# A graph step and 64 experts in one kernel: the flag count goes ahead of the second adjacency products, and expert outputs are scattered expert by expert

## The chip, the cores and the metric

The kernel runs on one core of one Trainium2 chip. The metric is the device time of one execution in microseconds. The core has a matmul engine (PE), a vector engine (DVE), an activation engine (ACT), a general engine (POOL) and one that only issues transfers (SP). Each works through its own instructions in order, and semaphores tie them together. ACT, SP and POOL also start DMA transfers; indirect ones, whose rows go to or come from places in a table, only POOL.

## The reference

```python
x = x + gnn(layernorm(x), adj)                 # x: 1354 x 128, adj: 1354 x 1354
x = x + ffn(layernorm(x))

def gnn(X, S, ...):
    R = rows of (S + I) divided by their sums
    Xf = Xa = X; Z = 0
    for n in range(2):
        probs = softmax((Xa @ W1.T @ W2.T) @ (Xa @ W3.T).T)
        A = the largest probs of each row whose sum before them is < 0.9, rescaled to sum 1
        Xf = R @ Xf
        Xa = A @ Xa
        Z = Z + Xf @ U1[n].T + Xa @ U2[n].T
    return layernorm(X + Z) * ln_g + ln_b

def ffn(x):                                    # 64 experts, 128 -> 256 -> 128, top 2
    gates = softmax of the two largest of x @ Wr + br
    out = sum over both experts e of gate_e * (relu(x @ W1[e] + b1[e]) @ W2[e] + b2[e])
```

## The kernel before

**Tiles.** The 1354 rows are T = 11 tiles of 128 partitions (the last has 74). `adj` stays in SBUF transposed; `probs` holds the attention rows, `cand` the largest 8 of each chunk of a row.

**One attention step** (n = 0, 1) has these pieces, each a helper:

- `logits` (PE) fills one of two PSUM sets of three banks, in turn; `claim_set` makes PE wait until what stood there two turns before has been read. The order of turns is the list `set_order`.
- `maxima` (DVE) takes the candidates out of the set, `exps` (ACT) reads the set and makes the exponentials.
- The tiles are cut in two parts (`PARTS`). For each part DVE runs `open_bracket`, several rounds of `bisect`, then `pick` (the 8 or 16 largest below the bracket) and `find_cut`, which calls `read_cut` (a scan and a chain of small operations: the smallest kept probability, the kept mass, and a flag for rows that are not settled). Every dependent DVE operation stands behind a drain (`settle`).
- `count_opens` (PE) sums the flags over the partitions with one small matmul. `read_opens` (DVE) copies the sums, and `settle_opens` loads them into a register, jumps over the code that settles flagged rows by longer search (`retry_row`), and makes the scales of the part.
- `mask` (n = 0), or `mark` and `mask_marked` (n = 1), clears what isn't kept. PE transposes a kept tile (`kept_transposed`), ACT copies it (`kept_copy`), PE multiplies it with the values (`attention`), ACT scales and copies the result (`attention_copy`).

In PE's program of the second step the order is: U2 products, all 11 second adjacency products (`adj_product(1, i)`), flag count, kept tiles. PE's small outputs share two PSUM banks in turn (`out_order`, `claim_out`).

**Sums.** h is collected from three kinds of parts (U2 products, second adjacency products, second attention). ACT writes each part to a ring of four buffers (`parts_of`), POOL adds it. Before its first add POOL must scale `a1` by the inverted row sums and add it to `g`, two large operations that wait for DVE's `V.reciprocal` of the row sums; the second adjacency products wait for them too.

**Experts.** DVE ranks each token within its expert. The slot of a token is expert x 96 + rank. POOL sends each of 11 tiles twice with an indirect DMA to `slot_x` in DRAM; ACT's queue loads the slots in four groups of 16 experts to `xg`, PE transposes them. SP streams the weights in 16 pieces of 1 MB through a ring of 8. PE runs both layers of expert after expert, ACT the relu, DVE copies each output to `ysb`, which has two halves of 8 experts. POOL stores each half to `slot_y`, and after the last one gathers both outputs of every token with 22 indirect DMAs; DVE adds them with their gates and SP stores the result:

```python
for i in range(T):
    for k in range(2):
        gp.indirect_dma_start(out=yg[k][:, i, :], out_offset=None, in_=slot_y,
                              in_offset=bass.IndirectOffsetOnAxis(ap=slot_i[:, k, i:i + 1], axis=0),
                              bounds_check=E * CAP - 1, oob_is_err=False).then_inc(s_yg[i], 16)
```

If an expert has more than 96 tokens, further rounds follow (`each_round`); with these inputs one round is enough.

## Time and profile before

| | |
|---|---|
| median of 3 runs | 565.37 us (564.39 to 567.27) |
| profiled execution: its time, its span | 566.26 us, 564.6 us |
| PE busy (matmul) | 335.6 us, 59% of the span |
| DVE busy | 327.5 us, 58% |
| ACT busy | 146.0 us, 26% |
| POOL busy | 77.1 us, 14% |
| mean granted PE clock | 0.786 of full speed |

The time of an execution is a little more than the span from its first to its last instruction. No engine is busy for the whole span: the stages have different owners, so a shared mean says little, and a stage must be read by itself. "Idle before" in a row of the timeline is the time that the engine stood before that instruction, and the name behind it is what ended it; "issue" is time in which it waited for nothing that the profile shows. A matmul of this kernel is two passes in the trace, so a product of 11 matmuls counts 22.

### The profile page before, as it was taken

The numbers are of one execution on the slowest core, as the hardware profiler recorded it, in microseconds if no ns is written. First come the engines' busy times: TensorE is split into PE (matmuls) and PEld (weight loads), VectorE is DVE, ScalarE is ACT, GpSimd is POOL, SyncE is SP. The second block draws the span as 40 slices with busy tenths as digits, with TensorE's granted clock in tenths as the row PEclk, the third lists the DMA queues.
The fourth block names the chain that finished last, engine by engine and source line by source line (L and its number), as shares of the span: only waits on it lengthen the run. The fifth ranks groups of instructions, "written<-read, shape, count | busy, mean of one in ns | idle before, by whom it ended". The sixth has DMA issues, their size and how long they took to land. (4 is left out here: it accounts for less than half of the span.)

```text
span 564.6 us, 7150 instructions
## 1 busy us (share of the span) xinstructions
PE 335.6 (59%) x2092; PEld 276.0 (49%) x2092; DVE 327.5 (58%) x1547; ACT 146.0 (26%) x349; POOL 77.1 (14%) x103
## 2 busy tenths in 40 slices
PE   1895429998994663299057049631252699999000
PEld 1452119994762452199057049631141489898000
DVE  4567967706989999900499989367620433232121
ACT  2363303542341123121022023310000035555000
POOL 0030000000000000621001001000375001110572
PEclk9998758999997885599678568855655779999555
DMA  9930000000000000000950000000033918922222
GB/s 304 411 134 2 1 2 2 3 1 0 2 1 2 1 1 1 1 1 1 348 225 0 1 2 1 7 0 2 15 101 99 181 73 288 303 77 55 58 52 69
DMA packets 18983, 39.86 MB, mean 71 GB/s; under 512 B 1784, under 2 KB 13318, under 8 KB 16888
## 3 DMA queue, kind: packets, MB, share of 16 engines
q1 hardware_dynamic: 10040, 29.95, 14.4%
q0 software_dynamic: 2304, 5.92, 3.6%
q10 hardware_dynamic: 6592, 3.46, 3.2%
q8 instruction: 18, 0.29, 0.2%
q14 instruction: 29, 0.24, 0.1%
HBM read 31.01 MB, written 8.43 MB: 70 GB/s over the span
## 5 line engine op out<-in xcount | busy, mean ns | idle before, releaser
L1012 DVE MAX8 cand<-psum 128x8 f32<-128x25 f32 (+3 forms) x715 | 79.1, 191 | 9.7 <-PE psum L447 9.1
L447 PE MATMUL psum<-t_a,t_q 128*128 128x512 f32 x132 | 61.8, 612 | 24.6 <-ACT probs L654 24.2
L482 PE MATMUL psum<-cs,probs 128*128 128x128 f32 (+1 forms) x242 | 37.3, 315 | 37.7 <-DVE probs L1112 27.4
L469 PEld LDWEIGHTS psum<-g,adj 128*128 128x128 f32 (+3 forms) x484 | 56.8, 191 | 2.7 <-issue 1.3
L469 PE MATMUL psum<-g,adj 128*128 128x129 f32 (+6 forms) x484 | 56.8, 277 | 0.0
L793 ACT ACTIVATE adj<-psum,probs 128x96 f32<-128x96 f32 x128 | 36.6, 337 | 69.7 <-PE psum L617 68.9
L654 ACT ACTIVATE probs<-psum,negmax 128x1354 f32<-128x1354 f32 x22 | 30.6, 1390 | 92.0 <-DVE negmax L1014 91.9
L447 PEld LDWEIGHTS psum<-t_a,t_q 128*128 128x128 f32 x132 | 26.0, 208 | 55.4 <-issue 35.7
L482 PEld LDWEIGHTS psum<-cs,probs 128*128 128x128 f32 (+1 forms) x242 | 32.5, 162 | 39.2 <-DVE probs L1112 28.0
L697 ACT ACTIVATE p_t<-psum 128x1280 f32<-128x1280 f32 x22 | 27.2, 1238 | 81.1 <-PE psum L482 81.1
L1031 DVE SCALAR_TENSOR_TENSOR t_a<-cand,mid 128x432 bf16<-128x432 f32 (+1 forms) x88 | 41.9, 538 | 0.7
L626 PE MATMUL psum<-adj 128*96 128x128 f32 x224 | 37.7, 292 | 1.3 <-DVE t_q L1337 1.1
L617 PE MATMUL psum<-probs,adj 128*128 128x96 f32 x224 | 33.9, 277 | 0.9 <-DVE probs L1328 0.9
L617 PEld LDWEIGHTS psum<-probs,adj 128*128 128x128 f32 x224 | 30.6, 199 | 1.2 <-issue 1.2
L492 PE MATMUL psum<-g,p_t 128*128 128x128 f32 (+1 forms) x242 | 30.8, 288 | 0.0
L492 PEld LDWEIGHTS psum<-g,p_t 128*128 128x128 f32 (+1 forms) x242 | 30.2, 206 | 0.1
L380 POOL TENSOR_TENSOR a<-a,rinv 128x1408 f32<-128x1408 f32 x1 | 2.5, 2537 | 193.5 <-DVEq L1181 193.5
L492 PE MATMUL psum<-f,p_t 128*128 128x128 f32 (+1 forms) x242 | 28.9, 277 | 0.0
L626 PEld LDWEIGHTS psum<-adj 128*96 128x96 f32 x224 | 26.7, 166 | 4.5 <-ACT adj L793 2.0
L403 POOL DMA_INDIRECT slot_x<-f,cand x22 | 22.2, 1011 | 48.0 <-issue 48.0
L492 PEld LDWEIGHTS psum<-f,p_t 128*128 128x128 f32 (+1 forms) x242 | 28.2, 194 | 0.0
L1343 DVE SCALAR_TENSOR_TENSOR a<-g,cand,a 128x128 f32<-128x128 f32 x22 | 7.8, 352 | 28.3 <-DMA g<-slot_y,cand 27.5
(186 smaller groups left out, 461.8 us busy)
## 6 DMA issues: line engine op xcount, KB each, us to landing
adj<-in_ew SPq DMA_DIRECT2D x14, 1024.0 KB, 7.6
adj<-in_adj_t SPq DMA_DIRECT2D x1, 6770.0 KB
slot_x<-p_t SPq DMA_DIRECT2D x1, 3072.0 KB, 31.8
probs<-slot_x ACTq DMA_DIRECT2D x4, 768.0 KB, 11.0
p_t<-in_ew SPq DMA_DIRECT2D x2, 1024.0 KB, 6.2
slot_y<-t_a POOLq DMA_DIRECT2D x4, 384.0 KB, 4.2
slot_y<-t_q POOLq DMA_DIRECT2D x4, 384.0 KB, 5.6
g<-in_x SPq DMA_DIRECT2D x1, 704.0 KB, 4.8
```

The costliest lines, as they stand in the source:

```text
L403: gp.indirect_dma_start(out=slot_x, out_offset=bass.IndirectOffsetOnAxis(ap=slot_i[:, k, i:i + 1], axis=0), in_=xn[:, i, :], in_offset=Non ...
L447: last = nc.tensor.matmul(ob[:, c0:c0 + w], t_q[:, i * P:(i + 1) * P], t_a[:, c0:c0 + w], start=True, stop=True)
L469: last = nc.tensor.matmul(ob[0:m, 0:D + 1 - n], adj[0:rows(c), c, i * P:i * P + m], v[0:rows(c), c, :], start=(c == 0), stop=(c == T - 1))
L482: last = nc.tensor.transpose(ob[0:rows(c), c * P:(c + 1) * P], probs[:, i, c * P:c * P + rows(c)], ident)
L492: last = nc.tensor.matmul(ob[:, 0:D], p_t[0:rows(c), j % 2, c, :], v[0:rows(c), c, :], start=(c == 0), stop=(c == T - 1))
L617: last = nc.tensor.matmul(psum[:, 2 + e % 2, c * CAP:(c + 1) * CAP], rw1[q % RING][:, e % QUAD, c * P:(c + 1) * P], xgt[:, e, :], start=Tr ...
L626: last = nc.tensor.matmul(psum[0:CAP, 4 + e % 2, 0:D], hid[:, e % 2, c, 0:CAP], rw2[e // QUAD % RING][:, e % QUAD, c, :], start=(c == 0), ...
L654: nc.scalar.activation(probs[:, i, 0:N], set_of("l", n, i)[:, 0:N], ACT.Exp, bias=negmax[:, i:i + 1], accum_out=zsum[:, i:i + 1]).then_inc ...
L697: nc.scalar.activation(pt[:, 0:NP - P], ob[:, 0:NP - P], ACT.Copy)
L793: last = nc.scalar.activation(hid[:, s % 2, c, 0:CAP], psum[:, 2 + s % 2, c * CAP:(c + 1) * CAP], ACT.Relu, bias=eb1s[:, bass.ds(e * FC + ...
L1012: V.max(cand[:, i, 8 * c:8 * c + 8], ob[:, c * width:(N if c == last else (c + 1) * width)])
L1031: V.scalar_tensor_tensor(out=junk[n][:, i - a, :], in0=cand[:, i, 0:cands], scalar=now[:, i:i + 1], in1=cand[:, i, 0:cands], op0=ALU.is_ge ...
```

## The change

The first part of the first step gets 8 tiles, and its order on DVE, PE and ACT is written anew: the maxima of tiles 8, 9 and 10 come behind the cut of the first part, and masks 0 and 1 directly after it is settled. `read_cut` joins the flag operations into one chain and drops the count of equals for n = 0 (find_ties goes). In the second step the inverse of the row sums is taken between the two halves of `pick`, PE counts the first part's flags before the second adjacency products, and 8 of these are spread among the kept tiles. `part_turn` gives every part its place in the ring.

In the experts, slots are ordered rank first (rank x 64 + expert), and each slot has two more columns: a number that names the token and its first expert. From these DVE makes, for every slot, the row of `token_y` where its output belongs. POOL scatters each expert's 96 rows there with one indirect DMA as soon as they are in `ysb` (16 buffers, one semaphore each); rows of empty slots fall outside the bounds. At the end SP loads `token_y` in four pieces.

```diff
-PARTS = (((0, 7), (7, T)), ((0, 6), (6, T)))
+PARTS = (((0, 8), (8, T)), ((0, 6), (6, T)))
@@ PE, second step
-            for i in range(T):
+            count_opens(1, 0)
+            for i in range(3):
                 adj_product(1, i)
+            kept_transposed(1, 0)
+            kept_transposed(1, 1)
+            attention(1, 0)
+            adj_product(1, 3)
...
+            adj_product(1, 5)
+            adj_product(1, 6)
+            attention(1, 3)
+            for i in range(7, T):
+                adj_product(1, i)
             nc.tensor.drain().then_inc(s_y, HELD)
-            first_tiles(1)
+            count_opens(1, 1)
@@ DVE, first step
+            pick_first(0, 0)
+            find_cut(0, 0)
             maxima(0, 8)
-            bisect(0, 0, 2)
+            read_opens(0, 0)
             maxima(0, 9)
...
             settle_opens(0, 0)
             mask(0)
-            bisect(0, 1, 1)
             mask(1)
+            maxima(0, 10)
@@ DVE, second step
-            pick(1, 0)
+            pick_first(1, 0)
             dve.wait_ge(s_rc[0], T)
             V.reciprocal(rinv[:, 0:T - 1], rrow[:, 0:T - 1])
             V.reciprocal(rinv[0:LAST, T - 1:T], rrow[0:LAST, T - 1:T])
             V.drain().then_inc(s_rinv, 1)
+            pick_second(1, 0)
             find_cut(1, 0)
@@ ACT, load of the slots
-                                  slot_x[q * SLOTS * CAP:(q + 1) * SLOTS * CAP, :].rearrange("(e c) d -> c e d", c=CAP)).then_inc(s_xg[q], 16)
+                                  slot_x.rearrange("(c e) d -> c e d", c=CAP)[:, q * SLOTS:(q + 1) * SLOTS, :]).then_inc(s_xg[q], 16)
@@ POOL
-                for q in range(2 * GROUPS):
-                    held(gp, s_yf, r * E + (q + 1) * HALF + 2)
-                    gp.dma_start(slot_y[q * HALF * CAP:(q + 1) * HALF * CAP, :].rearrange("(e c) d -> c e d", c=CAP),
-                                 ysb[q % 2][0:CAP, :, :]).then_inc(s_ys, 16)
...
+                held(gp, s_dest, r + 1)
+                for e in range(E):
+                    held(gp, s_yf, r * E + e + 3)
+                    gp.indirect_dma_start(out=token_y, out_offset=bass.IndirectOffsetOnAxis(ap=dest_i[0:CAP, e:e + 1], axis=0),
+                                          in_=ysb[e % SLOTS // HALF][0:CAP, e % HALF, :], in_offset=None, bounds_check=2 * NP - 1, oob_is_err=False).then_inc(s_ys[e % SLOTS], 16)
+                for q in range(SLOTS):
+                    held(gp, s_ys[q], 16 * GROUPS * (r + 1))
             each_round(gp, body)
+            gp.sem_inc(s_all, 1)
@@ SP, after the rounds
+            sp.wait_ge(s_all, 1)
+            for b, (i, j) in enumerate(PIECES):
+                n = min(N - i * P, P)
+                sp.dma_start(yg[0:n, i:j, :, :], token_y[2 * i * P:2 * (i * P + n * (j - i)), :].rearrange("(t p k) d -> p t k d", p=n, k=2)).then_inc(s_yg[b], 16)
@@ DVE, destinations
+                V.tensor_tensor(first_k, xg[:, :, D + 1], iota[0:CAP, :], ALU.is_equal)
+                V.tensor_tensor(first_k, first_k, xg[:, :, D], ALU.add)
+                V.tensor_scalar(dest_i, first_k, -1.0, NOWHERE, ALU.mult, ALU.add).then_inc(s_dest, 1)
```

The program text shows what each engine meets in which order. First PE in the second attention step, before, from the U2 products (on `us`) on. Products on `g,adj` are the adjacency products, 11 rows of matmuls each; those on `flags` the count; those on `cs,probs` the transposes of a kept tile:

```order
L456 MATMUL psum<-us,t_a 128x256 x11
L469 MATMUL psum<-g,adj 128x128 x110
L469 MATMUL psum<-g,adj 74x128 x11
L476 MATMUL psum<-flags,cs 1x6
L482 MATMUL psum<-cs,probs 128x128 x10
L482 MATMUL psum<-cs,probs 74x128
```

The same place after the change, up to the third kept tile:

```order
L485 MATMUL psum<-us,t_a 128x256 x11
L505 MATMUL psum<-flags,cs 1x6
L498 MATMUL psum<-g,adj 128x128 x33
L511 MATMUL psum<-cs,probs 128x128 x10
L511 MATMUL psum<-cs,probs 74x128
L511 MATMUL psum<-cs,probs 128x128 x10
L511 MATMUL psum<-cs,probs 74x128
L521 MATMUL psum<-g,p_t 128x128 x11
L498 MATMUL psum<-g,adj 128x128 x11
L511 MATMUL psum<-cs,probs 128x128 x10
```

The count moved ahead of all second adjacency products, and only three of these stand before the first kept tile.

Now DVE in the first attention step, before, from the last operation on the first part's flags: the bracket of the second part, the copies of the counted flags (`opens_i`, `some`), a round of bisection, the register load of the count.

```order
L1076 TENSOR_TENSOR flags<-flags,lo 128x7
L1020 TENSOR_SCALAR target<-zsum 128x4
L1021 TENSOR_SCALAR mid<-zsum 128x4
L1022 TENSOR_REDUCE hidden<-cand 128x4
L1084 CAST opens_i<-psum 1x7
L1085 TENSOR_REDUCE some<-psum 1x1
L1087 CAST some_i<-some 1x1
L1031 SCALAR_TENSOR_TENSOR t_a,mass<-cand,mid 128x88 x4
```

The same place after, from the last operation on the flags to the register load (the MAX rows are `maxima` of tiles 8 and 9):

```order
L944 TENSOR_TENSOR flags<-flags,cut 128x8
L1049 MAX cand<-psum 128x8 x11
L1051 TENSOR_REDUCE negmax<-cand 128x1
L1114 CAST opens_i<-psum 1x8
L1115 TENSOR_REDUCE some<-psum 1x1
L1117 CAST some_i<-some 1x1
L1049 MAX cand<-psum 128x8 x11
L1051 TENSOR_REDUCE negmax<-cand 128x1
L1124 TENSOR_LOAD some_i
```

The maxima of tile 8 now stand between the flags and the read of their count, and those of tile 9 between that read and the register load.

## Rows read from the trace of the kernel before

**Rows 1.** Timeline, PE: start us, us, line op, count [idle before <-releaser].

```profile
43.77 2.54 PE L447 MATMUL psum<-t_a,t_q 128*128 128x512 f32 x6 [0.17 <-ACT probs L654]
...
72.25 0.20 PE L476 MATMUL psum<-flags,cs 128*1 128x7 f32 x2 [9.84 <-DVE flags L1076]
...
84.33 2.61 PE L482 MATMUL psum<-cs,probs 128*128 128x128 f32 x11 [0.81 <-DVE probs L1105]
```

**Rows 2.** Timeline, DVE, first attention step: same columns.

```profile
47.48 0.17 DVE L1020 TENSOR_SCALAR target<-zsum 128x7 f32<-128x7 f32 x1 [1.80 <-ACT cand L656]
...
50.57 2.22 DVE L1012 MAX8 cand<-psum 128x8 f32<-128x113 f32 x11
...
72.03 0.17 DVE L1076 TENSOR_TENSOR flags<-flags,lo 128x7 f32<-128x7 f32 x1
...
78.92 0.17 DVE L1100 SCALAR_TENSOR_TENSOR kept<-zsum,kept 128x7 f32<-128x7 f32 x1 [3.94 <-issue]
```

**Rows 3.** Timeline, PE, second attention step.

```profile
241.23 27.21 PE L469 MATMUL psum<-g,adj 128*128 128x128 f32 x242
...
285.00 4.51 PE L482 MATMUL psum<-cs,probs 128*128 128x128 f32 x22 [16.11 <-DVE probs L1112]
```

**Rows 4.** Timeline, DVE, second attention step.

```profile
223.16 0.09 DVE L1057 MATCH_VALUE_LOAD t_a<-win,t_a 128x8 f32 x1
...
230.37 2.75 DVE L888 TENSOR_TENSOR_SCAN prefix<-seg,win 128x102 f32<-128x102 f32 x1
...
268.93 0.15 DVE L1084 CAST opens_i<-psum 1x6 int32<-1x6 f32 x1 [27.40 <-PE psum L476]
...
279.75 0.17 DVE L1100 SCALAR_TENSOR_TENSOR kept<-zsum,kept 128x6 f32<-128x6 f32 x1 [6.37 <-issue]
...
292.11 1.56 DVE L1109 MATCH_REPLACE8 t_f<-equals,probs 128x1362 f32<-128x1362 f32 x1
```

**Rows 5.** Timeline, POOL, second attention step.

```profile
230.37 2.54 POOL L380 TENSOR_TENSOR a<-a,rinv 128x1408 f32<-128x1408 f32 x1 [193.51 <-DVEq L1181]
...
233.04 2.94 POOL L382 TENSOR_TENSOR g<-g,a 128x1408 f32<-128x1408 f32 x1
...
235.94 3.07 POOL L386 TENSOR_TENSOR f<-f,parts_of 128x128 f32<-128x128 f32 x7
...
292.45 0.45 POOL L386 TENSOR_TENSOR a<-f,parts_of 128x128 f32<-128x128 f32 x1 [23.08 <-ACT parts_of L708]
```

**Rows 6.** Windows: PE, PEld, DVE, ACT, POOL busy us, PEclk, DMA share, GB/s.

```profile
268.90:285.00 16.10, 0.00 (x0) 0.00 (x1) 9.14 (x27) 0.00 (x0) 0.45 (x1) 0.59 0.96 374
```

**Rows 7.** Timeline, PE and DVE: the expert inputs are transposed.

```profile
440.39 0.85 PE L606 MATMUL psum<-cs,probs 96*128 96x96 f32 x8 [0.56 <-DMA probs<-slot_x]
...
453.70 1.20 DVE L1328 COPY probs<-psum 128x384 f32<-128x384 f32 x2 [0.35 <-PE psum L606]
```

**Rows 8.** Source lines, POOL: duration ns min/median/max, first and last start.

```profile
L403 POOL DMA_INDIRECT slot_x<-f,cand x22: 971/972/1467, 404.2 to 431.9; - x22
...
L408 POOL DMA_DIRECT2D slot_y<-t_a x4: 776/776/865, 466.9 to 514.5; - x4
...
L415 POOL DMA_INDIRECT g<-slot_y,cand x22: 992/997/1093, 527.0 to 554.4; - x22
```

**Rows 9.** Timeline, DVE: first and last expert output copied.

```profile
458.33 0.29 DVE L1337 COPY t_a<-psum 96x128 f32<-96x128 f32 x1 [3.43 <-PE psum L626]
...
521.37 0.29 DVE L1337 COPY t_q<-psum 96x128 f32<-96x128 f32 x1 [0.72 <-PE psum L626]
```

**Rows 10.** Timeline, POOL, DVE, SP: last gather, last sum, result stored.

```profile
554.40 1.00 POOL L415 DMA_INDIRECT g<-slot_y,cand  x1 [0.30 <-issue]
...
556.96 0.78 DVE L1343 SCALAR_TENSOR_TENSOR a<-g,cand,a 128x128 f32<-128x128 f32 x2 [1.66 <-DMA g<-slot_y,cand]
...
559.10 0.40 SPq L364 DMA_DIRECT2D out<-a  x1
```

**Rows 11.** Page, part 6: a load by SP, KB, us to landing.

```profile
g<-in_x SPq DMA_DIRECT2D x1, 704.0 KB, 4.8
```

More of the change, by code:

```diff
@@ L106, in build @@
         done = sb("done", [P, T, top_w])
+        rest = sb("rest", [P, T, top_w + 2])
+        hidden = rest[:, :, top_w]
         work = sb("work", [P, T, top_w])
@@ L205, in build @@
         gexp = small(T)
+        first_k = small(E)[0:CAP, :]
+        dest_i = small(E, dt=I32)[0:CAP, :]
         most = small(1)
@@ L754, in _ @@
                 u2_copy(i)
-            for i in range(T):
+            for i in range(3):
                 second_copy(i)
-            first_tiles(1)
+            kept_copy(1, 0)
+            kept_copy(1, 1)
+            attention_copy(1, 0)
+            second_copy(3)
+            kept_copy(1, 2)
+            attention_copy(1, 1)
+            second_copy(4)
+            kept_copy(1, 3)
+            attention_copy(1, 2)
+            second_copy(5)
+            second_copy(6)
+            attention_copy(1, 3)
+            for i in range(7, T):
+                second_copy(i)
+            kept_copy(1, 4)
+            kept_copy(1, 5)
+            attention_copy(1, 4)
             for i in range(6, T):
@@ L1001, in retry_row @@
                 settle()
[L1002 to L1003 removed]
+                if n == 1:
+                    list_equals(one, 1)
+                    settle()
                 with dve.If(any_flag(i) > 0):
@@ L1043, in bisect, with pick_first @@
                 settle()
-            def pick(n, part):
+            def pick_first(n, part):
                 a, b = PARTS[n][part]
@@ L1194, in _ @@
             bisect(1, 1, 4)
-            pick(1, 1)
+            pick_first(1, 1)
+            pick_second(1, 1)
             find_cut(1, 1)
@@ L1300, in first_sum @@
                 V.drain().then_inc(s_yf, 2)
-                for k in range(2):
-                    V.memset(yg[k], 0.0)
             def body(r):
-                if not isinstance(r, int):
-                    for k in range(2):
-                        V.memset(yg[k], 0.0)
                 for k in range(2):
@@ L1314, in body @@
                     V.tensor_scalar(ok2[:, k, :], rank[:, k, :], float(CAP), None, ALU.is_lt)
-                    V.tensor_tensor(slot[:, k, :], base[:, k, :], rank[:, k, :], ALU.add)
+                    V.scalar_tensor_tensor(out=slot[:, k, :], in0=rank[:, k, :], scalar=float(E), in1=base[:, k, :], op0=ALU.mult, op1=ALU.add)
                     settle()
@@ L1337, in group @@
                         V.tensor_copy(ysb[s // HALF][0:CAP, s % HALF, :], psum[0:CAP, 4 + s % 2, 0:D]).then_inc(s_yf, 1)
-                with dve.Fori(0, GROUPS) as g:
-                    group(g)
-                for i in range(T):
-                    dve.wait_ge(s_yg[i], (r + 1) * (2 * 16))
-                    for k in range(2):
-                        V.scalar_tensor_tensor(out=acc[:, i, :], in0=yg[k][:, i, :], scalar=gate[:, k, i:i + 1], in1=acc[:, i, :], op0=ALU.mult, op1=ALU.add)
-                        settle()
-            each_round(dve, body)
+                for q in range(GROUPS):
+                    group(q)
+            each_round(dve, body)
+            for i in range(T):
+                for b, piece in enumerate(PIECES):
+                    if piece[0] == i:
+                        dve.wait_ge(s_yg[b], 16)
+                for k in range(2):
+                    V.scalar_tensor_tensor(out=acc[:, i, :], in0=yg[:, i, k, :], scalar=gate[:, k, i:i + 1], in1=acc[:, i, :], op0=ALU.mult, op1=ALU.add)
+                    settle()
             V.drain().then_inc(s_acc, 1)
```

317 lines of the change are left out of this document (156 added, 161 removed).

## The prediction

> **What bounds the kernel now.** I read the windows by stage first, then the timeline of each engine where two engines leave gaps opposite each other, then the durations by source line.
>
> The program is a chain of stages with a different owner each. Near the end of the second attention step two engines take turns where they could work side by side. PE runs the second adjacency products, 242 matmul passes in 27.21 us, 2.47 us for each of 11 tiles [rows 3]. DVE stands for 27.40 us over the same stretch, waiting for a sum that PE makes in 0.2 us but that is queued behind those products [rows 4]. When DVE then works, PE stands for 16.11 us before the first kept tile [rows 3]. This is the largest hole in the trace, and it lies on the path: all that DVE does next (more bisection, the cut, the masks) and all of the expert part follows it.
>
> In the expert part the owner changes. The inputs come in and are transposed from 440.39 to 454.90 [rows 7]. PE then makes the 64 experts; DVE copies the first output at 458.33 and the last at 521.37, so 63 steps take 63.04 us, 1.00 each [rows 9]. After that PE is done and POOL is the bound: 22 gathers, 1.30 us from start to start (1.00 busy, 0.30 before the next), the last at 554.40, landed at 556.96, result stored from 559.10 [rows 8, 10].
>
> **The change part by part.** Times are on the clock of the profiled execution before (566.26 us, of which 564.6 are span); its terms are added up at the end.
>
> *First attention step, +2 us.* The first part grows from 7 to 8 tiles, and the maxima of tiles 8, 9 and 10 move behind its cut. DVE's work from 47.48 to the flags at 72.2 holds four maxima of 2.4 us and 15.1 of other work [rows 2]. After: the eighth tile's logits are on PE at 43.77 for 2.54 us [rows 1], its maxima end at 48.7, its exponential lets the bracket start at 50.6 (the same 1.8 us later as now), and the work is 15.1 + 1.1 for one more tile - 1.8 for the five fewer dependent steps of the cut: flags at 65.0. But PE can reach the flag count only behind the logits of tile 10, and these need the bank of tile 8, whose maxima now come after the flags: 65.0 + 2.4 maxima + 1.6 exponential + 2.5 logits + 0.2 count = 71.8. DVE, whose next instruction reads that count, stands some 4.4 us. Then 0.6 to read it, maxima of tile 9 (2.4), and the register load and jump over the retry code that now cost 3.9 [rows 2] and 0.3: first mask from 79.2, as today (79.28). The second kept tile is late instead: PE's transpose of it needs tile 10's bank, read only after the maxima of tile 10, which now stand behind two masks: 79.2 + 3.1 + 2.4 + 1.7 = 86.4 against 84.33 [rows 1]. From there PE is busy almost without a break to the end of the step. So +2.1, and the later waits about cancel; bounds 0 and +5.
>
> *Reciprocals ahead of the second pick, and the count ahead of the products, -31 us.* The row sums' inverses move from 230.0 to 223.2, the place of the match-replace round [rows 4]. POOL's two large operations, 2.54 and 2.94 us [rows 5], start 6.9 us earlier, and so does everything that waits for them: the U2 products that PE had to stop (POOL empties their buffers) end at 241.23 - 6.9 = 234.4 [rows 3]. DVE's scan took 2.75 us while POOL's first operation ran, to its end within 0.2 us, so it was locked out [rows 4, 5]; a match-replace that overlapped a POOL add took 1.56 and the add 0.45 [rows 4, 5], what both take alone. So the pick stays as fast and the cut is no longer blocked: DVE's 11.2 us from 230.37 to 241.53 (268.93 - 27.40) become 11.2 - 5.5 + 0.4 left for small adds = 6.1, to 236.5. PE has the count by 234.4 + 0.3. DVE reads it at 236.5 instead of 268.93: -32.4.
>
> The rule of the Trainium skill for this is in SBUF — State Buffer, section "SBUF: two separate sides": one port pair is locked for a whole instruction by either side, against POOL only when the DVE operation has two SBUF inputs or a two-port mode. By that rule too match-replace is free and the scan is not; were all DVE work locked out, 5.5 us would come back, as the rival below.
>
> The 27 us of products do not vanish: they fill PE's holes. From 236.5 on DVE repeats its old schedule 32.4 us earlier, so the first mask pair lets PE start at 252.6. PE must then do 8 products and 4 attentions at 2.47 and 4 transposes at 1.3 (half of the 2.61 that one took at the slow clock [rows 1]), plus 2 us for a slow start, 37 us: 290. DVE needs the second count at 329.7 - 32.4 = 297. So 7 us are spare and the products cost nothing; with cold matmuls at twice the price this cover is gone (a rival). Two small terms: 8 adds of POOL, 0.45 each [rows 5], now fall into DVE's busy time, bounds 0 and 4, taken 1.5; and the jump over the retry code cost 6.37 us at 279.75 while the weights filled the DMA engines (0.96 share, 374 GB/s) [rows 4, 6] against 3.94 [rows 2]. The weights now start some 20 us later, so that jump gets about 2.4 cheaper and the last one dearer by as much: 0, bounds -4 and +4. Together -32.4 + 1.5 = -31.
>
> *Expert inputs in rank order, -4 us.* The four loads had 512-byte pieces; a quarter took 3.6 us with its transposes (14.5 / 4) [rows 7]. Now each partition reads 8,320 bytes in one piece. At the 374 GB/s of the weights [rows 6] a quarter takes 2.1, less than its transposes: 2.2 at the pace of two 0.6 us copies, 3.1 at PE's slow clock. So 8.8 to 12.4 instead of 14.5; taken -3.8. The three operations for the destinations lie beside the first expert, the two extra columns beside PE's ranks: 0. The 22 sends stay as they are.
>
> *Scatter per expert, -5.5 us.* Gone are the eight stores and 22 gathers; 64 scatters of 96 rows come on POOL. No row shows 96. A 128-row scatter takes 0.97 busy, a store of 768 pieces 0.78 [rows 8]; in proportion to rows it would be 0.73. With the 0.30 between two, a scatter costs 1.03 to 1.30; I take 1.22, nearer the 128-row scatter, since the cheap store shows a floor that does not shrink with rows. The wait in front of each is free when already met (the cadence of 1.28 holds across one in the sends). PE makes an expert in 1.00, so POOL becomes the bound, and 16 buffers are enough that it doesn't hold PE back (0.22 x 64 = 14). First scatter 458.7 - 3.8 = 454.9; last 454.9 + 63 x 1.22 = 531.8; landed + 2.2 = 534.0; end of round on POOL + 1.4; load by SP + 4.4 (a 704 KB load takes 4.8 [rows 11]) = 539.8; 11 tiles of sums at 0.86 = 549.3; stored from 549.8 against 559.10 [rows 10]: -9.3 including the -3.8.
>
> Sum: + 2.1 - 31 - 9.3 = -38.2; 566.3 - 38.2 = 528.1. The profiled execution lies 0.9 above the median of the runs, so **527 us**.
>
> **Rivals.**
> *Cheap scatters:* at 1.03 PE and POOL finish together; 63 x 0.19 = 12 less, 515. For it: 768 pieces cost only 0.78. Against: a fixed part. 0.17.
> *The products come back:* PE's clock falls between its short bursts (it is 0.59 in the idle window [rows 6]), 8 products and 4 attentions cost up to 2.47 more each, 30 us, of which 7 are covered; half of it gives 12, 539. Against: the first products start right behind the U2 products, as they do now. 0.12.
> *Port lock holds for the pick too:* +5.5, 533; or the first step loses 5: 530. 0.12, inside the range.
> *Scatters do not overlap (the other side):* each waits for the landing of the one before, 2.2 + 0.3 = 2.5 us; + 63 x 1.28 = 81, 608. It decides from 1.22 + 38 / 63 = 1.82 us a scatter. Against: the sends run at 1.28 with landings of 2.2. 0.03.
> The Trainium skill speaks for that side, in DMA: Bandwidth & Descriptors, "Rules for kernel authors": coalesce small transfers, below 64 KB mostly overhead is paid; its fit of 2.0 us and bytes at 436 GB/s, one after another, would be an estimated 2.1 us for 48 KB and a slower kernel. The sends' cadence in the trace contradicts it as an issue cost.
>
> **How the numbers follow.** The forecast has 0.56 with 519 to 535. Range for 8 in 10: half of the cheap-scatter case below (511) and the returning products above (539). Slower holds the 0.03, same 0.02 (0.5% is about what a measurement of this kernel can tell), faster the rest.
>
> **What would show it.** DVE's wait for the count at 268.93 shrinks below 1 us, PE's first second-step mask wait stands near 253, a new DVE wait of 4 us stands in the first step, scatters stand 1.2 apart on POOL with no gap, and PE ends 10 us or more before POOL. Wrong, if scatters cost over 1.3, if DVE waits for the second count, or if retry rows run.

## The result and the profile after

| | kernel before | changed kernel |
|---|---|---|
| median of the runs, us | 566.32 (4 runs, 564.39 to 567.73) | 535.40 (4 runs, 534.54 to 535.70) |
| profiled execution, us (span) | 566.26 (564.6) | 535.70 (533.8) |

The ratio is 0.9454, with a 95% interval of 0.9420 to 0.9488: 30.9 us less. The forecast was 527, its range 511 to 539. The direction and the two large mechanisms came as forecast; 8.4 us less were gained than I had said, and the rest of this document is about where they went. The time lies inside the stated range, but 0.4 us outside the 519 to 535 that the forecast itself had a chance for.

From the page after: the busy times of the engines (in us, with the number of instructions), and three DMA queues (packets, MB, share). ScalarE's queue (q10) needs 832 packets where the kernel before needed 6,592, and the software queue (q0) moves 2.81 MB where it moved 5.92. The last two, of the kind "instruction", matter further below.

```profile
PE 338.0 (63%) x2092; PEld 279.1 (52%) x2092; DVE 318.3 (60%) x1538; ACT 145.6 (27%) x349; POOL 108.3 (20%) x137
...
q10 hardware_dynamic: 832, 3.51, 2.6%
...
q8 instruction: 19, 0.31, 0.2%
q14 instruction: 34, 0.28, 0.2%
```

Timeline of PE after: start and length in us, source line, shapes, and in brackets the idle time before it with what ended it. The count of the second step (L505 at 240.26) now stands ahead of the products, and the first kept tile is at 256.38 where it was at 285.00 [rows 3]. In the first step tile 10's logits took 4.88 us, twice the 2.54 of [rows 1], and the second kept tile came at 88.57 and not at 84.33. The last row is PE's last expert product.

```profile
69.32 4.88 PE L476 MATMUL psum<-t_a,t_q 128*128 128x512 f32 x6 [16.14 <-ACT probs L695]
...
88.57 2.58 PE L511 MATMUL psum<-cs,probs 128*128 128x128 f32 x11 [2.91 <-DVE probs L1135]
90.94 4.36 PE L521 MATMUL psum<-f,p_t 128*128 128x128 f32 x22
...
133.00 1.88 PE L467 MATMUL psum<-t_a,mix 128*128 128x512 f32 x4
...
235.60 4.73 PE L485 MATMUL psum<-us,t_a 128*128 128x256 f32 x10 [6.33 <-ACT parts_of L719]
240.26 0.20 PE L505 MATMUL psum<-flags,cs 128*1 128x6 f32 x2
240.96 9.43 PE L498 MATMUL psum<-g,adj 128*128 128x128 f32 x66 [0.50 <-ACT parts_of L719]
256.38 4.96 PE L511 MATMUL psum<-cs,probs 128*128 128x128 f32 x22 [6.00 <-DVE probs L1142]
...
295.76 0.19 PE L505 MATMUL psum<-flags,cs 128*1 128x5 f32 x2 [1.81 <-DVE flags L950]
...
313.35 2.61 PE L511 MATMUL psum<-cs,probs 128*128 128x128 f32 x11 [4.54 <-DVE probs L1142]
...
492.08 0.68 PE L667 MATMUL psum<-p_t,adj 128*96 128x128 f32 x4 [0.32 <-ACT adj L831]
```

Timeline of DVE after. The read of the count (L1114) waits for nothing at 241.52, where it stood for 27.40 us at 268.93 [rows 4], but the same line waits 6.61 us in the first step. The scan took 0.53 where it took 2.75 [rows 4]. Two idle times put down to "issue" are the register loads with the jumps over the retry code, 4.63 and 4.60; "jump" stands for both together from here on.

```profile
74.37 0.15 DVE L1114 CAST opens_i<-psum 1x8 int32<-1x8 f32 x1 [6.61 <-PE psum L505]
...
232.18 0.60 DVE L1097 MATCH_REPLACE8 t_f<-win,t_f 128x432 f32<-128x432 f32 x1
...
236.08 0.53 DVE L927 TENSOR_TENSOR_SCAN prefix<-seg,win 128x102 f32<-128x102 f32 x1
236.68 0.29 DVE L929 TENSOR_TENSOR done<-prefix,target 128x96 f32<-128x96 f32 x1
...
241.52 0.15 DVE L1114 CAST opens_i<-psum 1x6 int32<-1x6 f32 x1
...
250.60 0.17 DVE L1130 SCALAR_TENSOR_TENSOR kept<-zsum,kept 128x6 f32<-128x6 f32 x1 [4.63 <-issue]
...
308.08 0.17 DVE L1130 SCALAR_TENSOR_TENSOR kept<-zsum,kept 128x5 f32<-128x5 f32 x1 [4.60 <-issue]
...
426.47 1.20 DVE L1357 COPY probs<-psum 128x384 f32<-128x384 f32 x2 [0.36 <-PE psum L647]
...
519.18 9.29 DVE L1381 SCALAR_TENSOR_TENSOR a<-g,cand,a 128x128 f32<-128x128 f32 x22 [25.38 <-DMA g<-token_y]
```

Timeline of POOL after: its two large operations in the second step, and the first and the last scatter. 63 steps take 77.32 us.

```profile
229.20 2.54 POOL L392 TENSOR_TENSOR a<-a,rinv 128x1408 f32<-128x1408 f32 x1 [192.75 <-DVEq L1211]
231.89 2.94 POOL L394 TENSOR_TENSOR g<-g,a 128x1408 f32<-128x1408 f32 x1
...
432.29 0.92 POOL L440 DMA_INDIRECT token_y<-t_a,cand  x1 [24.39 <-DVE t_a L1372]
...
509.61 0.92 POOL L440 DMA_INDIRECT token_y<-t_q,cand  x1 [0.30 <-DMA token_y<-t_q,cand]
```

A window after (length, busy us of PE, PEld, DVE, ACT and POOL, granted clock, DMA share, GB/s): the weights load while DVE jumps from 303.48 to 308.08.

```profile
295.50:313.00 17.50, 7.60 (x46) 7.25 (x46) 12.15 (x20) 3.16 (x5) 0.45 (x1) 0.71 1.01 397
```

Timeline of SP after: the load of all outputs, and the store of the result, which was at 559.10 [rows 10].

```profile
515.19 1.88 SPq L374 DMA_DIRECT2D g<-token_y  x4
528.58 0.39 SPq L376 DMA_DIRECT2D out<-a  x1
```

Read side by side on the profiled executions: the first send went from 404.19 to 379.26 us (-24.9), and the time from there to the store from 154.91 to 149.32 (-5.6). That is the whole 30.5.

### The profile page after: what moved, and what is told of

It is laid out like the page before. It is cut to its first block and busy times, and to the rows that moved or that the text cites. A ratio compares the mean times of both kernels' runs of the same rounds, so it can differ in the third digit from the quotient of the medians.

```text
span 533.8 us, 7244 instructions
## 1 busy us (share of the span) xinstructions
PE 338.0 (63%) x2092; PEld 279.1 (52%) x2092; DVE 318.3 (60%) x1538; ACT 145.6 (27%) x349; POOL 108.3 (20%) x137
## 3 DMA queue, kind: packets, MB, share of 16 engines
q0 software_dynamic: 2752, 2.81, 1.7%
## 5 line engine op out<-in xcount | busy, mean ns | idle before, releaser
L498 PEld LDWEIGHTS psum<-g,adj 128*128 128x128 f32 (+3 forms) x484 | 58.9, 196 | 2.8 <-issue 1.4
L498 PE MATMUL psum<-g,adj 128*128 128x129 f32 (+6 forms) x484 | 59.2, 283 | 0.5 <-ACT parts_of L719 0.5
L831 ACT ACTIVATE adj<-psum,probs 128x96 f32<-128x96 f32 x128 | 36.7, 337 | 66.0 <-PE psum L658 65.4
L511 PEld LDWEIGHTS psum<-cs,probs 128*128 128x128 f32 (+1 forms) x242 | 33.5, 166 | 30.5 <-DVE probs L1142 16.9
L440 POOL DMA_INDIRECT token_y<-t_a,cand x32 | 29.4, 918 | 34.2 <-DVE t_a L1372 26.0
L440 POOL DMA_INDIRECT token_y<-t_q,cand x32 | 29.3, 916 | 9.7 <-issue 5.5
L521 PE MATMUL psum<-f,p_t 128*128 128x128 f32 (+1 forms) x242 | 30.4, 285 | 0.0
L521 PEld LDWEIGHTS psum<-f,p_t 128*128 128x128 f32 (+1 forms) x242 | 29.7, 202 | 0.0
L521 PE MATMUL psum<-g,p_t 128*128 128x128 f32 (+1 forms) x242 | 29.4, 279 | 0.0
L521 PEld LDWEIGHTS psum<-g,p_t 128*128 128x128 f32 (+1 forms) x242 | 28.9, 198 | 0.1
## 6 DMA issues: line engine op xcount, KB each, us to landing
slot_x<-p_t SPq DMA_DIRECT2D x1, 3120.0 KB, 32.1
```

The lines of the kernel that those rows point to most:

```text
L440: gp.indirect_dma_start(out=token_y, out_offset=bass.IndirectOffsetOnAxis(ap=dest_i[0:CAP, e:e + 1], axis=0), in_=ysb[e % SLOTS // HALF][0 ...
L498: last = nc.tensor.matmul(ob[0:m, 0:D + 1 - n], adj[0:rows(c), c, i * P:i * P + m], v[0:rows(c), c, :], start=(c == 0), stop=(c == T - 1))
L511: last = nc.tensor.transpose(ob[0:rows(c), c * P:(c + 1) * P], probs[:, i, c * P:c * P + rows(c)], ident)
L521: last = nc.tensor.matmul(ob[:, 0:D], p_t[0:rows(c), j % 2, c, :], v[0:rows(c), c, :], start=(c == 0), stop=(c == T - 1))
L831: last = nc.scalar.activation(hid[:, s % 2, c, 0:CAP], psum[:, 2 + s % 2, c * CAP:(c + 1) * CAP], ACT.Relu, bias=eb1s[:, bass.ds(e * FC + ...
```

## The experiments

Each kernel was timed beside the kernel before on the same chip, and the ratio is to that; the last column is ratio times 566.32, so that rows of different chips can be compared with each other and with the changed kernel's 535.4.

| run | median, us | ratio (95% interval) | ratio x 566.32 |
|---|---|---|---|
| attention part alone | 541.11 | 0.9563 (0.9540 to 0.9586) | 541.6 |
| expert part alone | 561.31 | 0.9918 (0.9895 to 0.9942) | 561.7 |
| first step's count early | 529.44 | 0.9349 (0.9333 to 0.9366) | 529.5 |
| first step as before | 530.17 | 0.9361 (0.9342 to 0.9379) | 530.1 |
| inverses late | 541.66 | 0.9568 (0.9538 to 0.9597) | 541.9 |
| products in one block | 532.89 | 0.9414 (0.9388 to 0.9440) | 533.1 |
| final load not behind POOL's jump | 532.49 | 0.9405 (0.9378 to 0.9432) | 532.6 |
| weights behind the jump | 532.20 | 0.9404 (0.9373 to 0.9435) | 532.6 |
| one dummy matmul | 535.61 | 0.9459 (0.9426 to 0.9491) | 535.7 |
| combined | 521.26 | 0.9213 (0.9185 to 0.9241) | 521.8 |

Of the kernel that scattered 64 rows there is one run, 536.85 us.

### The two parts apart

The first kernel takes from the diff all that concerns attention, the second all that concerns slots, scatters and the final load.

> The kernel before with the attention part of the change alone: step 0 with 8 + 3 tiles, the shorter cut, reciprocals ahead of the second pick, count ahead of the second products, products spread. Expert part as before. Theory (the two parts add up): the last attention sum of the second step ends 25.8 us earlier and the first send 24.9 earlier, as in the changed kernel, and nothing of it is lost later: 566.3 - 24.9 = 541.4 us, ratio 0.956. Rival (the expert part takes some back, since the weights start to load about 20 us later and PE could then wait for them at the first experts): a wait for DMA at the first experts, 545 or more.

> The kernel before with the expert part of the change alone: slots rank first, one scatter per expert, one load of all outputs in token order. Attention as before. Theory: 5.6 us less from the first send to the store, as in the changed kernel: 566.3 - 5.6 = 560.7, ratio 0.990; scatters 1.22 us apart, end of round 3.5. Rival (a part of the 5.6 hangs on when the weights load, which the attention part moves): inputs loaded at another pace than a quarter each 3.1 us, and a result more than 1 us away from 560.7.

Measured: 541.11 and 561.31, that is -25.3 and -5.1 against their runs of before; their sum of 30.4 stands against 30.9 for both. The parts add up, as far as intervals of 1 to 2 us on each can tell. In the attention kernel no wait for a DMA stands before PE's first expert products, so the later loading of the weights is hidden there, as it is in the changed kernel.

### The first step: 5.7 us lost where 2.1 were forecast

The theory was that the count of the flags, queued on PE behind tile 10's logits, is what delays DVE, and with it the banks of the kept tiles. The first edit moves that one line:

```
             for i in range(1, T):
+                if i == T - 1:
+                    count_opens(0, 0)
                 logits(0, i)
                 ...
-            count_opens(0, 0)
             kept_transposed(0, 0)
```

> The changed kernel with one line moved: in the first step PE counts the flags ahead of tile 10's logits instead of behind them. Theory (the 5.7 us that the first step lost are the count queued behind the late logits, at the slow clock, and the kept tiles' banks behind them): DVE's wait of 6.61 us for the count falls below 0.5, the first two masks and tile 10's maxima move up by about 6, PE's first attention starts near 85 instead of 90.94, the second step's first query product comes near 127.5 instead of 133.0: 535.4 - 5.5 = 530. Rival (PE is the bound of this step from the first kept tile on, and its slow clock and not the wait costs the time; the order of the rest costs it too): the wait moves to another place, 534 to 535.

The second edit puts the whole first step back (on DVE; PE and ACT accordingly):

```
-            for i in range(8):
+            for i in range(7):
                 maxima(0, i)
             open_bracket(0, 0)
-            for k in range(STEPS_OF_CUT[0]):
-                bisect(0, 0, k)
-            pick_first(0, 0)
-            find_cut(0, 0)
-            maxima(0, 8)
-            read_opens(0, 0)
-            maxima(0, 9)
-            settle_opens(0, 0)
...
+            bisect(0, 0, 0)
+            maxima(0, 7)
+            bisect(0, 0, 1)
+            maxima(0, 8)
+            bisect(0, 0, 2)
+            maxima(0, 9)
+            pick_first(0, 0)
+            maxima(0, 10)
+            find_cut(0, 0)
```

> The changed kernel with the first attention step in the order of the kernel before on PE, ACT and DVE (7 + 4 tiles, maxima of tiles 7 to 10 between the bisections); the shorter cut stays. Theory (the new order of the first step is what loses 5.7 us): first query product of the second step at 127.3 or, with the shorter cut of two parts on the path (some 1 us each), up to 2 earlier; 535.4 - 5.7 = 529.7, down to 528. Rival (the loss is in the shared code, such as the cut or the retry code's jump, and not in the order): 535.

Measured 529.44 and 530.17: the order of the first step, and in it this one line, held the loss. Timeline of PE with the count early:

```profile
65.49 0.20 PE L505 MATMUL psum<-flags,cs 128*1 128x8 f32 x2 [12.24 <-DVE flags L945]
69.38 4.88 PE L476 MATMUL psum<-t_a,t_q 128*128 128x512 f32 x6 [3.69 <-ACT probs L696]
...
84.29 4.31 PE L521 MATMUL psum<-f,p_t 128*128 128x128 f32 x22
...
126.31 1.88 PE L467 MATMUL psum<-t_a,mix 128*128 128x512 f32 x4
```

The count is at 65.49 and tile 10's logits still take 4.88, but nobody waits for them any more: DVE's 6.61 us are gone, the first attention is at 84.29 (90.94 before the edit), and the second step's first query product at 126.31 (133.00). With that line moved the eight-tile first part costs no more than the old order (the two intervals overlap, and the old order has its first query product at 126.02). The rival, a PE that is the bound anyway, falls: PE moved up by as much as DVE.

### The inverses of the row sums

```
             pick_first(1, 0)
-            dve.wait_ge(s_rc[0], T)
-            V.reciprocal(rinv[:, 0:T - 1], rrow[:, 0:T - 1])
-            V.reciprocal(rinv[0:LAST, T - 1:T], rrow[0:LAST, T - 1:T])
-            V.drain().then_inc(s_rinv, 1)
             pick_second(1, 0)
+            dve.wait_ge(s_rc[0], T)
+            ...
             find_cut(1, 0)
```

> The changed kernel with the inverses of the row sums moved back behind the second pick of the first part; the count stays ahead of the products. Theory (the early inverses are worth something because POOL's two large operations then overlap the match-replace round, which they do not block, and not the cut, which they do, and because PE restarts the U2 products earlier): POOL's operations start 6.8 us later, the scan takes 2.75 again instead of 0.53, U2 restarts at 242.4 instead of 235.6, the count is on PE at 247 and read by DVE near 247 instead of 241.5: 535.4 + 5.5 = 541. Rival (the count ahead of the products gives all of it, the place of the inverses nothing): 535.4.

Measured 541.66, 6.3 us more than the changed kernel where 5.5 were expected (this execution came to the pick 0.9 us earlier than the changed kernel's, so its count is read 5.6 us later and not the 4.7 between 241.52 and 246.24). Timeline of DVE, and of POOL's two operations in the same kernel:

```profile
230.90 0.59 DVE L1097 MATCH_REPLACE8 t_f<-win,t_f 128x432 f32<-128x432 f32 x1
...
235.15 2.75 DVE L927 TENSOR_TENSOR_SCAN prefix<-seg,win 128x102 f32<-128x102 f32 x1
237.98 2.90 DVE L929 TENSOR_TENSOR done<-prefix,target 128x96 f32<-128x96 f32 x1
...
246.24 0.15 DVE L1114 CAST opens_i<-psum 1x6 int32<-1x6 f32 x1 [0.59 <-PE psum L505]
```

```profile
235.14 2.54 POOL L392 TENSOR_TENSOR a<-a,rinv 128x1408 f32<-128x1408 f32 x1 [198.57 <-DVEq L1212]
237.83 2.94 POOL L394 TENSOR_TENSOR g<-g,a 128x1408 f32<-128x1408 f32 x1
```

The scan ends with POOL's first operation, the first comparison (L929, 2.90 us against 0.29 in the changed kernel) with its second, within 0.3 us: DVE stands still in both. The match-replaces run here without POOL and take 0.59; beside POOL's large operations, in the changed kernel, they took 0.59 to 0.60 (its row at 232.18). The place of the inverses is thus worth some 6 of the 33 us that the count's read moved up, and the count ahead of the products the rest. Two things hang on that place, and they are of nearly one size here: DVE's own blocked cut, and the U2 products, which restart 6 us later (at 241.56) and hold PE's count back. DVE waits only 0.59 for that count, so removing one of the two alone would have brought little; no run does so. That the scan and the comparison stand still beside POOL is also what the Trainium skill says (SBUF — State Buffer, "SBUF: two separate sides"): whichever side starts first holds the shared port pair for a whole instruction, and a DVE operation takes part in it in a two-port mode, or with two SBUF inputs against a POOL operation that reads SBUF. The trace agrees: both have two, and wait. The match-replace's row names two tiles as well and it was not held; by the rule it would have to read only one of them (a MATCH_VALUE_LOAD stands before each), which no run here tests.

### The spreading of the products, and the weights

The change does not only count first, it also spreads the 11 products between the first kept tiles. The next kernel keeps the count first and puts the products back into one block (PE's part is shown, ACT and POOL follow the same order):

```
             count_opens(1, 0)
-            for i in range(3):
+            for i in range(T):
                 adj_product(1, i)
             kept_transposed(1, 0)
             kept_transposed(1, 1)
             attention(1, 0)
-            adj_product(1, 3)
             kept_transposed(1, 2)
             ...
-            for i in range(7, T):
-                adj_product(1, i)
             nc.tensor.drain().then_inc(s_y, HELD)
```

> The changed kernel with the second adjacency products in one block of 11 behind the count, instead of spread between the first kept tiles and attentions; PE, ACT and POOL in the same new order. Theory (the count ahead of the products is what counts; from the count read at 241.5 to the second count's flags at 295.5 PE has 54 us for some 37 us of work, in whatever order): PE ends the products near 267.7 and the four attentions near 284, DVE waits for nothing, 535.4 within 1. Rival (without the spreading the products hold back the kept tiles, whose copies and banks hold back the rest): PE not through when the second flags come, a wait of DVE at the second count, 538 or more.

Measured 532.89: both were wrong, the block is 2.5 us faster. PE does as the theory said (products from 239.67 for 27.21, the fourth attention done at 282, then 13 us of idle time). What differs comes later:

```profile
304.77 0.17 DVE L1109 SCALAR_TENSOR_TENSOR kept<-zsum,kept 128x5 f32<-128x5 f32 x1 [1.86 <-issue]
```

```profile
285.00:300.00 15.00, 0.19 (x2) 0.09 (x2) 13.57 (x38) 0.00 (x0) 0.00 (x0) 0.55 1.01 424
300.00:306.00 6.00, 5.03 (x31) 4.74 (x32) 3.81 (x9) 2.54 (x4) 0.00 (x0) 0.70 0.20 81
```

DVE's jump over the retry code takes 1.86 us and not 4.60. The drain by which PE lets SP load the expert weights stands behind the last product in the changed kernel, which is at 294, and in this one behind the fourth attention, at 282. So here the weights' traffic (424 GB/s up to 300) is nearly over at the jump, while in the changed kernel it lasts from 295.5 to 313, over the jump. Whether that is the cause is told by a kernel that keeps the spreading and moves only that drain:

```
-            nc.tensor.drain().then_inc(s_y, HELD)
             count_opens(1, 1)
             kept_transposed(1, 4)
             kept_transposed(1, 5)
             attention(1, 4)
+            nc.tensor.drain().then_inc(s_y, HELD)
```

> The changed kernel with one line moved: PE lets SP start the expert weights' loads behind the fifth attention of the second step (about 309 us) instead of behind the last adjacency product (294); the products stay spread. Theory (the block version was 2.5 us faster because of when the weights load and not because of PE's order: in the changed kernel they fill the DMA engines from 295.5 to 313 while DVE jumps over the retry code at 303.4 to 308.1, and the jump takes 4.60 instead of 1.86): the second jump takes 1.9, PE's wait at 313.35 shrinks by 2.7, and 535.4 - 2.6 = 532.8. Rival (the spreading itself costs it, by more switches between kinds of matmuls or a slower clock): 535.

Measured 532.20, and the lines are:

```profile
305.34 0.16 DVE L1130 SCALAR_TENSOR_TENSOR kept<-zsum,kept 128x5 f32<-128x5 f32 x1 [2.18 <-issue]
```

```profile
309.05 3.56 SPq L365 DMA_DIRECT2D adj<-in_ew  x7
```

The weights start at 309.05, the jump takes 2.18, and 3.2 us are back (2.8 by the ratios), a little more than the 2.6 expected. So the spreading of the products is worth nothing in itself, and cost some 2.5 us by moving a transfer onto a jump. The other kernels say the same: this last jump takes 4.43 to 4.77 us in all eight whose weights load over it, and 1.84 to 2.18 in the five where they don't (the kernel before, the expert part alone, one block, weights behind the jump, combined).

Why the jump waits can be seen in the DMA queues of the kind "instruction". Below, q14 (packets, MB, share) in a window inside the jump: of the changed kernel at 305.9 to 306.4, and of the kernel with the weights moved at 303.45 to 303.9. Between the start of the jump (303.48 and 303.16) and these windows q14 has no packet.

```profile
q14 instruction: 1, 0.01, 5.0%
```

```profile
q14 instruction: 1, 0.01, 4.3%
```

This one packet of 8 KB starts 2.6 us after the start of the jump in the changed kernel and 0.3 after it in the other, and the jump ends 2.0 and 1.8 us after the packet's start. All 13 kernels have such a packet in this jump: 2.5 to 2.8 us after its start with the weights in the queues, 0.04 to 0.34 without, and each time the jump ends 1.8 to 2.0 later. What grows is thus the time until the packet comes. (A q8 packet of 16 KB falls into the jump too in the eight slow ones, 1.7 to 1.9 us after its start, and none in the five quick ones; the jump's end doesn't follow it as closely, 2.5 to 3.1 later.) That it is the code behind the jump is not shown, as the trace doesn't name a packet's content. The Trainium skill says the same of the mechanism (Runtime: NRT & Kernel Launch, "Instruction fetch mechanics"): a taken branch whose target is outside the engine's two pages of code forces a DMA fetch of the target page before execution goes on. The trace agrees with it in the part that it can show: a packet on an instruction queue inside each jump, and an end that moves with it.

### The scatters

```
-   ap=dest_i[0:CAP, e:e + 1] ... in_=ysb[...][0:CAP, e % HALF, :]
+   ap=dest_i[0:64, e:e + 1]  ... in_=ysb[...][0:64, e % HALF, :]
```

> The changed kernel with each scatter sending 64 rows instead of 96: rows 64 to 95 of every expert's output are left out, and the output buffer is filled with zeros near the start. It gives the slope of POOL's cost over rows. Theory (the cost is nearly all fixed, as 0.97 at 128 rows and 0.92 at 96 say: 0.0016 us a row): 0.87 us busy, 1.17 apart, last scatter 3 us earlier, near 532. Rival (in proportion to rows): 0.61 busy, 0.91 apart, so that PE at 1.00 is the bound, near 521.

Measured 0.91 us busy and 1.21 apart, and the time is 536.85, none of it gained. One of its rows:

```profile
511.01 0.91 POOL L441 DMA_INDIRECT token_y<-t_q,cand  x1 [0.30 <-DMA token_y<-t_q,cand]
```

64, 96 and 128 rows take 0.91, 0.92 and 0.97 (the last from [rows 8]). Both expectations were too low: the slope between 96 and 128 rows does not go on below 96. (The first scatter came at 433.75, 1.5 us later than in the changed kernel, which is about the whole difference.) The cost of a scatter here is that of the instruction, and not of its rows. In the changed kernel PE's last expert product ends at 492.76, 17 us before the last of POOL's scatters starts.

### The end of the round

```
-            each_round(sp, body)
-            sp.wait_ge(s_all, 1)
+            each_round(sp, body, lambda: sp.wait_ge(s_all, 1))
+            for q in range(SLOTS):
+                sp.wait_ge(s_ys[q], 16 * GROUPS)
...
-            each_round(gp, body)
-            gp.sem_inc(s_all, 1)
+            each_round(gp, body, lambda: gp.sem_inc(s_all, 1))
```

(The function given is called only where there is more than one round.)

> The changed kernel with the load of all outputs started by the scatters' own semaphores, for which SP waits, instead of by POOL after its end of round (the waits and the jump over the code of further rounds). Theory (the end of round lies on the path: 3.5 us from the last landing to the load's issue where I had 1.4, 2.47 of it POOL's jump): SP issues the load within 0.7 us of the landing, 535.4 - 2.8 = 532.6. Rival (SP has the same jump, or its own issue time shows instead, since the load needs the last landing anyway): 535.

Measured 532.49. The load is issued at 512.81, 2.17 after the last scatter started at 510.64, where it was 5.58 after it (515.19 against 509.61):

```profile
512.81 1.88 SPq L377 DMA_DIRECT2D g<-token_y  x4
```

In the changed kernel the chain that ended last has the last scatter's landing, and behind it POOL's jump (start us, us, what):

```profile
509.61 2.10 DMA token_y<-t_q,cand
...
512.68 2.47 issue
```

So 3.4 us of the changed kernel's end were POOL's waits and its jump; SP has no such time in front of its load. The median moved by 2.9.

### The expert inputs

```
-                stay_awake(4)
+                stay_awake(1)
```

> The changed kernel with one dummy matmul (two passes) instead of four ahead of the expert inputs' transposes. Theory (the inputs are bound by their loads, 3.1 us a quarter, and the dummies, 6.31 us from 409.25 on, only hide the first quarter's load): PE starts the first quarter earlier, waits for DMA at each of the others, and the last input copy still ends near 427.7: 535.4 within 0.6. Rival (the dummies bind the start and so the end): up to 2 us less; second rival (without them PE's clock is low in the transposes and the first experts): 1 to 3 us more, the first scatter later than 432.3.

Measured 535.61. Timeline of PE:

```profile
408.28 1.83 PE L452 MATMUL psum<-cs 128*128 128x448 f32 x2 [14.80 <-DMA slot_x<-f,cand]
413.68 12.42 PE L647 MATMUL psum<-cs,probs 96*128 96x96 f32 x64 [3.57 <-DMA probs<-slot_x]
```

The first quarter is landed 5.4 us after the last send's landing, where the dummies end after 6.1; PE starts earlier and all the same the last input copy ends 18.42 us after the dummies' start in both kernels. The reason isn't the one I gave: PE does not wait for the later quarters at all here. Its granted clock is at the lower level (0.50 from 413.6 to 427), 64 transposes run in one piece of 12.42 us, 3.1 a quarter, and the loads keep just that pace: with the dummies PE has the higher clock part of the time and waits for the second and the third quarter instead (0.57 us to 418.12, 0.94 to 421.26, 3.1 apart). The two limits are of one size, and taking one away shows the other. My expectation was right in the time and wrong in what PE would wait for; the low clock that the second rival named did come, and cost nothing.

### All that helped, together

> The changed kernel with all that helped: the first step's count ahead of tile 10's logits, tile 10's maxima ahead of the second mask (the second kept tile's transpose waited for the bank that they free), the second products in one block with the weights' loads behind four attentions, the final load started by the scatters' semaphores. Theory (these lie on the path one behind the other and add up): 535.4 - 6.0 - 1.4 - 2.5 - 2.9 = 522.6. Rival (the earlier first step moves PE into a slower clock, or the second jump meets the weights again): 525 or more.

The edit beyond those shown is one line: tile 10's maxima stand between the first mask and the second, so that the second kept tile's bank is free sooner. Measured 521.26, ratio 0.9213 (0.9185 to 0.9241), 1.3 below the 522.6 expected and 14 us below the changed kernel. How much of it that one line gives was not measured by itself.

```profile
82.80 3.24 PE L515 MATMUL psum<-f,p_t 128*128 128x128 f32 x22
...
123.75 1.88 PE L461 MATMUL psum<-t_a,mix 128*128 128x512 f32 x4
```

```profile
296.23 0.17 DVE L1113 SCALAR_TENSOR_TENSOR kept<-zsum,kept 128x5 f32<-128x5 f32 x1 [1.89 <-issue]
```

```profile
513.44 0.40 SPq L378 DMA_DIRECT2D out<-a  x1
```

The first attention is at 82.80, the first query product at 123.75 (133.00 in the changed kernel), the jump takes 1.89, and the result is stored at 513.44.

## Why the prediction had the two large mechanisms right and the sum 8 us too low

**Products off the wait: right.** DVE's read of the count moved from 268.93 to 241.52; with the 5.7 that the first step lost, -33.1 where -32.4 was said, and the wait is gone. POOL's operations, the pick of unchanged length beside them, the short scan and the U2 restart (235.60) all came as worked out, and putting the inverses back cost 6.3. That the products cost nothing was right: PE ends them at 293.94 and DVE reads the second count at 301.25 without a wait, 7.3 us of cover where 7 were said. But the spreading was not needed.

**The jumps: the step that said 0 was wrong by 1.0.** I let the first get 2.4 cheaper and the last as much dearer. The first went from 6.37 to 4.63 (-1.7), the last from 1.89 to 4.60 (+2.7). That the weights make a jump dearer was right, and the run with the weights moved shows that the 2.7 can be had. With the read (-33.1) that is -32.1; the second step to its last attention sum came to -31.5 (362.11 to 336.29, less the 5.7), which leaves 0.6 for POOL's small adds in DVE's time, where I had 1.5.

**The first step: +2.1 predicted, +5.7 measured, just beyond the bound of 5.** The failed step is "2.5 logits": I took the price of the logits in [rows 1] (2.54), which stand in a busy stretch. PE had been idle for 16 us ahead of them, and they took 4.88; DVE's wait was 6.61 and not 4.4. The granted clock (third number from the end) is at the higher level in the row that I took, and at the lower one here. First the kernel before, then the changed kernel:

```profile
43.80:46.30 2.50, 2.50 (x6) 1.02 (x6) 1.80 (x10) 1.04 (x3) 0.00 (x0) 1.00 0.00 0
```

```profile
69.30:74.10 4.80, 4.78 (x6) 1.83 (x6) 0.00 (x0) 0.23 (x1) 0.00 (x0) 0.50 0.00 0
```

The flags themselves were right (65.0 predicted; the last flag operation ends at 65.4). "The later waits about cancel" failed too: the second kept tile came at 88.57, 2.2 later than 86.4, and the first attention behind it took 4.36 where it took 3.00 before, another slow start. These two make up the 3.6 that were missing. The wait was foreseen but not the remedy, one moved line.

**The rest of the attention part** gave back 0.9 us between the last attention sum (-25.8) and the first send (-24.9), where PE's last products before the sends ran slower (those 192 wide took 0.84 and not 0.49). Nothing of this was in the sum.

**Expert inputs: -3.8 predicted, -2.3 measured.** A quarter takes 3.1 us, the upper end of my bounds. The 2.1 us by the weights' 374 GB/s was the wrong neighbour: 780 KB in 3.1 us, in pieces of 8,320 bytes, are 258 GB/s, and the window from 410 to 420 shows 251 with the DMA engines' share at 1.00.

**Scatters: right, 1.22 predicted and measured**, with PE's last product done 17 us before POOL's last scatter starts (14 predicted). That 96 rows would cost so nearly what 128 do was a choice between bounds, and it held. The cheap-scatter rival needed a cost in proportion to rows, which does not exist here: 0.91 for 64 rows. The serial rival is out by the cadence of 1.22 with landings after 2.1 or more. The fit of the Trainium skill (DMA: Bandwidth & Descriptors, "Anatomy of one DMA — SWDGE (gpsimd) path") made an estimated 2.1 us of a scatter of 48 KB, and the last one landed 2.10 after its start. As the landings overlap, this is not what a scatter costs in the row of 64; that is POOL's 0.92 and 0.30.

**End of the round: 1.4 predicted, 3.5 measured.** The term is mis-sized because a part of it was missing: I had counted the waits and not the jump over the code of further rounds, 2.47 us on POOL. The load (3.99, 4.4 said) and the sums (9.29, 9.5 said) were right.

In us, predicted and measured: first step +2.1 and +5.7; second step to the last attention sum -31 and -31.5; from there to the first send 0 and +0.9; experts -9.3 and -5.6. That is -38.2 and -30.5. No rival came true. The 535.4 lies between the forecast and the rival of returning products (539), but not because products came back: its place comes from the first step, the end of the round and the inputs.

## What to carry to other kernels

Where an engine stands for a tiny result of another, look at what is queued ahead of the producer and move the producer, in every place where the pattern occurs: the same change removed a wait of 27 us and made one of 6.6, both by the place of one count on PE. Price work that follows an idle time of PE at the clock that the trace grants after such a hole, not at its price in a busy stretch. And list what each moved transfer will now lie under: a jump over untaken code cost 2.5 us more under full DMA engines than under quiet ones, and it belongs into the sum wherever an engine passes one, at the end of a loop too.

## What the runs showed of the hardware that was not expected

- The last jump over the retry code on DVE takes 1.84 to 2.18 us with quiet DMA engines and 4.43 to 4.77 with them full (4.60 at a share of 1.02 and 417 GB/s in the changed kernel). In all 13 traces an 8 KB packet on the instruction queue q14 starts inside it, and it ends 1.8 to 2.0 us after that packet's start. The first jump in the second step took 4.33 to 4.63 with a DMA share of 0.01 (two such packets, the first 1.5 to 1.8 us after its start), and 6.18 to 6.37 under the weights (one, 4.2 to 4.4 after it); why its packets start later than the last jump's even so is open.
- A scatter costs POOL the same for 64 and 96 rows (0.91 and 0.92) and hardly more for 128 (0.97), plus 0.30 to the next.
- Match-replace (0.59) is untouched by large POOL operations at the same time; a scan and a two-input comparison stand until POOL's operation ends (2.75 and 2.90 us instead of 0.53 and 0.29).
- Tile 10's six logits passes took 4.88 us after 16 us of idle PE, and 2.54 in a busy stretch; 64 input transposes stayed at the lower clock level for their whole 12.4 us when only one dummy matmul went ahead.
- Two limits of the input stage have the same pace of 3.1 us a quarter, the loads and PE at its lower clock, so that the edit that took time off PE's side alone shows no gain.
